# Last attention of a four-layer kernel: scores in float32r on 64-row halves, plain maxima, X summed on TensorE

### What is the reference?

```python
# layer 3, attention: N = 2048 queries, M = 1601 keys, D = 256, H = 16, DK = 16
q = split_heads(x_norm @ Wq.T + bq)      # (16, 2048, 16)
k = split_heads(context @ Wk.T + bk)     # (16, 1601, 16)
v = split_heads(context @ Wv.T + bv)
s = q @ k.T / 4                          # masked keys get a very large negative number
x = x + merge_heads(softmax(s) @ v) @ Wo.T + bo
```

### What does the change do?

Queries and keys are split in two float32r parts (high and rest) instead of three bf16 parts. A head's stack has 48 rows (three products of parts), one row for the mask and two for the negated maximum; heads of even number stand on rows 0 to 63, odd ones on rows 64 to 127, and matmuls of the two halves alternate in the order of work. The maxima are taken on 48 products of 512 keys and four packed leftovers of 4 x 66 keys to a unit, by plain reductions, since the mask is now in the product; VectorE no longer reads the mask. The twelve first maxima run ahead of their unit. The rows of maxima reach the stack by a DMA from ScalarE's copy instead of straight from that copy. Keys and values are computed in F1 and the test of the mask in F2, stored to DRAM and loaded as the attention begins; the separate head stage is gone. The output projection accumulates X in PSUM by a matmul with the identity, and ScalarE copies the sum back to X. The parts not shown are the loads and stores, and the query projection, which follows the shape of the key projection.

```diff
-def ffn_order(ffn, norms, norm):
+def ffn_order(ffn, norms, norm, aside):
 
     out = weave((ffn.rise_steps(0), 0.0, 1.0), (norms.steps(norm, 3), 0.0, 1.0))
     for qb in range(4):
-        parts = [(ffn.fall_steps(qb), 0.0, 1.0)]
+        parts = [(ffn.fall_steps(qb), 0.0, 1.0), (aside[qb], 0.0, 0.9)]
         if qb < 3:
...
+class L3Keys:
...
+    def steps(self):
+        return [(self, "part", p) for p in self.parts] + [(self, "value", (kt,)) for kt in range(KT)]
...
     def tensor(self, e, at, step, key):
+        k, PS = self.k, self.k.PS
+        if step == "part":
+            half, c = key
+            c0, cn = CHUNKS[c]
+            b = self.ring.take(at, ("k3", key))
+            at.wait_ge(self.ld, "all")
+            for hf in range(2):
+                m = e.matmul(PS[:, b, 0:cn], self.wk[:, hf, half * 128:half * 128 + 128], k.ctxT[:, hf, c0:c0 + cn],
+                             start=hf == 0, stop=hf == 1)
+            m.then_inc(*k.pe_proj.up(("k3", *key)))
+        elif step == "value":
+            kt, = key
+            r = KROWS[kt]
+            b = self.ring.take(at, ("v3", kt))
+            for hf in range(2):
+                e.matmul(PS[0:r, b, 0:272], k.ctxT[:, hf, kt * 128:kt * 128 + r], self.wv[:, hf, :], start=hf == 0,
+                         stop=False)
+            e.matmul(PS[0:r, b, 0:272], k.onesf[0:1, 0:r], self.bv[:], start=False, stop=True).then_inc(
+                *k.pe_proj.up(("v3", kt)))
...
+class L3Mask:
...
+    def tensor(self, e, at, step, key):
+        k = self.k
+        if step == "same":
+            c, = key
+            k0, kn = CHUNKS[c]
+            b = self.ring.take(at, ("same", c))
+            for t in range(NT):
+                at.wait_ge(*self.mask.ready(t))
+                m = e.matmul(k.PS[:, b, 0:kn], k.onesb[:], self.mask.mb[:, t, k0:k0 + kn], start=t == 0, stop=t == 15)
+            m.then_inc(*k.pe_misc.up(("same", c)))
...
 class L3Attention:
...
     def max_steps(self, u):
-        return ([(self, "max", (u, h, qt, c)) for h in range(4) for qt in range(4) for c in range(4)]
-                + [(self, "rows", (u,))] + [None] * 4 + [(self, "turn", (u, h)) for h in range(4)])
+        return [(self, "max", (u, pr, qt, c, hh)) for pr in range(2) for qt in range(4) for c in range(3)
+                for hh in (1, 0)] + [(self, "rest", (u, pr, hh)) for pr in range(2) for hh in (1, 0)]
+
+    def rows_steps(self, u):
+        return [(self, "rows", (u,)), None, None, (self, "turn", (u,))]
...
-    def head(self):
-        out = [(self, "load", ())]
-        out += weave(([(self, "part", p) for p in self.firsts], 0.0, 1.0), (self.norms.steps(6, 3), 0.0, 0.9))
-        out += [(self, "stack", (0,)), (self, "stack", (1,))]
-        rest = ([(self, "same", (c, i)) for c in range(4) for i in range(3)] + [(self, "flag", ())]
-                + [(self, "value", (kt,)) for kt in range(KT)] + [(self, "part", p) for p in self.seconds])
-        out += weave((self.max_steps(0), 0.0, 1.0), (rest, 0.0, 0.8))
-        return [s for s in out if s]
-
     def order(self, next_load):
-        out = [(self, "begin", ())]
+        ahead = 12
+        out = [(self, "begin", ()), (self, "load", ())] + self.key_loads(0)
+        out += [(self, "part", (0, 0))] + self.query_loads(0, 0) + [(self, "rows load", ()), (self, "value load", ())]
+        rest = self.norms.steps(6, 3)
+        for c in range(1, 4):
+            rest += [(self, "part", (0, c))] + self.query_loads(0, c)
+        maxima = [s for u in range(16) for s in self.max_steps(u)]
+        out += weave((maxima[:52] + self.rows_steps(0) + maxima[52:52 + ahead], 0.0, 1.0), (rest, 0.0, 0.7))
+        done = 52 + ahead
+        later = []
...
             if u:
-                parts = [(self.divide_steps(u - 1), 0.03, 0.5), (self.project_steps(u - 1), 0.55, 1.0)]
-            slots = [a + b for a, b in zip(slots, [[]] * 5 + spread(weave(*parts), 58) + [[]] * 2)]
+                parts += [(self.divide_steps(u - 1), 0.03, 0.5), (self.project_steps(u - 1), 0.55, 1.0)]
+            if u == 0:
+                parts.append(([(self, "part", (1, c)) for c in range(4)], 0.1, 0.9))
+            if u == 1:
+                parts.append((self.key_loads(1) + [s for c in range(4) for s in self.query_loads(1, c)], 0.0, 1.0))
+            if u in (4, 8):
...
-                                out += [(self, "stack", (u // 4 + 1,))] if u < 12 else next_load
-                    if h == 2:
-                        out += slots[5 * kt + 2]
-                    out.append((self, "score", (u, kt, h)))
-                    out += slots[5 * kt + (0, 1, 3, 4)[h]]
+                for i in range(4):
+                    out.append((self, "score", (u, kt, i // 2, i % 2)))
+                    if done < len(maxima):
+                        step = maxima[done]
+                        out.append(step)
+                        if step[1] == "rest" and step[2][1:] == (1, 0):
+                            later = self.rows_steps(step[2][0])
+                    out += later[:1]
+                    later = later[1:]
+                    done += 1
+                    if i == 1:
+                        out += slots[3 * kt]
+                out += slots[3 * kt + 1]
+                if before:
+                    out.append((self, "attend", before))
+                    if before[1] == KT - 1:
+                        out.append((self, "take", before[:1]))
+                out += slots[3 * kt + 2]
                 before = (u, kt)
         out += [(self, "attend", before), (self, "take", before[:1])]
         return [s for s in out if s]
 
...
+
+    def query_stack(self, e, at, key):
+        k = self.k
...
+        src = self.qd[(0, 0, 1)[blk], g * 64:g * 64 + 64, cs].rearrange("(r h p) n -> h p r n", h=2, p=16)
+        e.dma_start(self.Qs[64 * hh + 16 * blk:64 * hh + 16 * blk + 16, s, :, cs].bitcast(F32), src[hh]).then_inc(
+            *self.query_loaded(g, c)[0].up((g, hh, blk), 16))
...
+            self.query_stack(e, at, key)
+        elif step == "turn":
+            u, = key
+            s, q = u // 4 % 2, slice(u % 4 * 512, u % 4 * 512 + 512)
+            at.wait_ge(k.ac_rows, (3, u))
+            if u > 7:
+                at.wait_ge(k.pe_out, (3, 13 * (u - 8) + 12))
+            for h in range(4):
+                o = 64 * (h % 2) + 49
+                e.dma_start(self.Qs[o:o + 2, s, h // 2, q].bitcast(F32),
...
+            u, pr, qt, c, hh = key
+            g, s, q0, cs = u // 4, u // 4 % 2, u % 4 * 512 + qt * 128, slice(512 * c, 512 * c + 512)
+            rows = slice(64 * hh, 64 * hh + 49)
+            masked = step == "max masked"
             b = ring.take(at, ("max", key))
-            at.wait_ge(self.ld_stack[s], (u // 4, 5))
-            e.matmul(PS[:, b, 0:kn], self.Qs[0:96, s, h, q0:q0 + 128], self.Ks[0:96, s, h, k0:k0 + kn], start=True,
-                     stop=True).then_inc(*k.pe_max.up((3, *key)))
+            at.wait_ge(self.ld_row, "all")
+            at.wait_ge(self.ld_k[s], (g, 1, 2))
+            at.wait_ge(*self.query_loaded(g, u % 4))
+            m = e.matmul(PS[:, b, :], self.Qs[rows, s, pr, q0:q0 + 128], self.Ks[rows, s, pr, cs], start=True,
+                         stop=not masked)
+            if masked:
+                m = e.matmul(PS[:, b, :], k.identb[:], self.mask.mb[:, u % 4 * 4 + qt, cs], start=False, stop=True)
+            m.then_inc(*k.pe_max.up((3, *key)))
+        elif step in ("rest whole", "rest masked"):
+            u, pr, hh = key
+            s, ks = u // 4 % 2, slice(M - 66, M)
+            rows = slice(64 * hh, 64 * hh + 49)
+            masked = step == "rest masked"
+            b = ring.take(at, ("rest", key))
...
+                q0 = u % 4 * 512 + qt * 128
+                ps = PS[:, b, 66 * qt:66 * qt + 66]
+                m = e.matmul(ps, self.Qs[rows, s, pr, q0:q0 + 128], self.Ks[rows, s, pr, ks], start=True,
+                             stop=not masked)
+                if masked:
+                    m = e.matmul(ps, k.identb[:], self.mask.mb[:, u % 4 * 4 + qt, ks], start=False, stop=True)
+            m.then_inc(*k.pe_max.up((3, *key)))
         elif step == "turn":
-            u, h = key
-            b = ring.take(at, ("turn", key))
+            u, = key
...
-            at.wait_ge(*self.mask.ready(NT - 1))
-            at.wait_ge(self.ld_wo, "all")
+                m = e.matmul(PS[:, b, qt * 128:(qt + 1) * 128], self.nm[:, u % 2, qt, :], k.identb[:], start=True,
+                             stop=True)
+            m.then_inc(*k.pe_rows.up((3, u)))
...
-            u, kt, h = key
+            u, kt, pr, hh = key
             s, q = u // 4 % 2, slice(u % 4 * 512, u % 4 * 512 + 512)
             r = KROWS[kt]
             ks = slice(kt * 128, kt * 128 + r)
-            n = 2 * (13 * u + kt) + h // 2
+            n = 2 * (13 * u + kt) + pr
+            rows, ps = slice(64 * hh, 64 * hh + 51), PS[0:r, 2 * (n % 2) + hh, :]
+            masked = step == "score masked"
```

(171 more changed lines are left out.)

359 lines of the change are left out of this document (182 added, 177 removed).

### What did one profiled run look like?

The page is one execution under the profiler, slowest core; times in us unless marked ns, Lnnn a source line. Parts: engine busy times, 40 slices in busy tenths (PEclk is TensorE's granted clock), DMA queues, the critical chain, the costliest instruction groups (busy, mean ns, idle before and its releaser), DMA issues.

```text
span 2968.1 us, 35462 instructions
## 1 busy us (share of the span) xinstructions
PE 2603.2 (88%) x12672; PEld 1254.3 (42%) x12672; DVE 1854.0 (62%) x4857; ACT 1254.8 (42%) x1668; POOL 510.0 (17%) x285
## 2 busy tenths in 40 slices
PE   8999999988587849999889997758999999999978
PEld 3322222223222217786647785523333333333267
DVE  5676777876487673244522536634867787787476
ACT  2333334444164402224311325423655666666753
POOL 0333333433032245000045200000000000000011
PEclk8999999999598879998768998866999999999989
DMA  3000000000200032000032000161003003000032
GB/s 111 1 1 1 1 1 1 1 1 1 98 27 1 1 118 89 1 1 1 1 107 88 23 1 8 35 86 38 1 1 39 1 1 39 1 29 1 1 137 91
DMA packets 44252, 87.80 MB, mean 30 GB/s; under 512 B 5669, under 2 KB 31785, under 8 KB 43049
## 3 DMA queue, kind: packets, MB, share of 16 engines
q1 hardware_dynamic: 44074, 85.52, 10.5%
HBM read 77.74 MB, written 7.77 MB: 29 GB/s over the span
## 4 chain that ended last, share of the span: by engine, by line
PE 55%; DVE 10%; issue 5%; ACT 4%; DMA 2%; SPq 0%; POOL 0%; DVEq 0%; ACTq 0%; POOLq 0%
PE PS L2183 8%; PE PS L1296 6%; PE PS L2138 6%; PE PS L2164 5%; PE PS L913 4%; PE PS L1254 2%; PE PS L1277 2%; PE PS L1278 2%; PE PS L1279 2%; PE PS L895 1%; PE PS L2206 1%; DVE xg L323 1%; PE PS L1080 1%; PE PS L1071 1%; PE PS L372 1%
## 5 line engine op out<-in xcount | busy, mean ns | idle before, releaser
L2326 DVE CUSTOM_DVE_ANT_0 trash<-PS,mb 128x400 bf16<-128x400 f32 (+1 forms) x1024 | 529.4, 573 | 188.6 <-PE PS L2138 187.0
L2267 ACT ACTIVATE P<-PS 128x1024 f32<-128x1024 f32 (+1 forms) x416 | 410.3, 1022 | 246.4 <-PE PS L2164 242.6
L2138 PE MATMUL PS<-Ks,Qs 96*128 96x400 bf16 (+1 forms) x1024 | 341.4, 347 | 47.3 <-DMA Ks<-k_parts 32.7
L681 ACT ACTIVATE P<-PS 128x1024 f32<-128x1024 f32 (+1 forms) x208 | 212.7, 1024 | 317.7 <-PE PS L596 294.8
L2164 PE MATMUL PS<-Qs,Ks 99*128 99x512 bf16 (+1 forms) x832 | 309.5, 387 | 11.9 <-ACT Qs L2253 11.6
L713 DVE TENSOR_REDUCE pm<-PS 128x1 f32<-128x400 f32 (+1 forms) x512 | 264.9, 562 | 75.5 <-PE PS L562 72.8
L2183 PE MATMUL PS<-P,V 128*17 128x512 f32 (+1 forms) x1664 | 257.9, 608 | 2.0 <-ACT P L2267 2.0
L2138 PEld LDWEIGHTS PS<-Ks,Qs 96*128 96x128 bf16 x1024 | 96.6, 98 | 343.1 <-DVE pm L2326 234.5
L609 PE MATMUL PS<-P,V 128*64 128x512 f32 (+1 forms) x832 | 227.5, 625 | 4.9 <-ACT P L681 4.9
L519 POOL TENSOR_TENSOR odd<-odd,P 128x1024 f32<-128x1024 f32 x64 | 164.7, 2573 | 255.8 <-ACT P L681 255.8
L1147 POOL TENSOR_SCALAR mb<-mi 128x1601 bf16<-128x1601 int32 x28 | 157.3, 5618 | 96.6 <-DMA mi<-in_mask 95.7
(11 more groups left out here) (347 smaller groups left out, 4845.2 us busy)
## 6 DMA issues: line engine op xcount, KB each, us to landing
mi<-in_mask SPq DMA_DIRECT2D x32, 800.5 KB, 4.3
We<-in_L_ffn_w SPq DMA_DIRECT2D x16, 1024.0 KB, 7.3
Wg<-gate_rows SPq DMA_DIRECT2D x8, 1024.0 KB, 11.1
Qs<-q_parts SPq DMA_DIRECT2D x24, 256.0 KB, 15.5
Ks<-k_parts SPq DMA_DIRECT2D x24, 200.1 KB, 16.7
q_parts<-T SPq DMA_DIRECT2D x8, 384.0 KB, 2.5
X<-in_x SPq DMA_DIRECT2D x4, 512.0 KB, 8.5
ex<-in_L_ffn_experts SPq DMA_DIRECT2D x8, 256.0 KB, 5.5
```

Source lines behind the costliest of these rows:

```text
L681: e.activation(self.P[0:r, n % 4, :, :], PS[0:r, b:b + 2, :], ACT.Exp, scale=0.125).then_inc(*k.ac_exp.up(("A", n)))
L2138: e.matmul(PS[:, b, 0:kn], self.Qs[0:96, s, h, q0:q0 + 128], self.Ks[0:96, s, h, k0:k0 + kn], start=True, stop=True).then_inc(*k.pe_max.up ...
L2267: e.activation(self.P[0:r, n % 4, :, :], PS[0:r, b:b + 2, :], ACT.Exp, scale=0.25).then_inc(*k.ac_exp.up((3, n)))
L2326: e.tensor_tensor_reduce(k.trash[:, n % 2, 0:kn], PS[:, ring.of(("max", key)), 0:kn], self.mask.mb[:, t, k0:k0 + kn], 1.0, -3.0e38, ALU.ad ...
```

### What were the times without the change?

| | |
|---|---|
| time, median of 3 runs | 2951.6 us (2940.38 to 2952.14) |
| profiled execution, its own time | 2969.89 us |
| its span in the profile | 2968.1 us |
| busy in the span | PE 88%, DVE 62%, ACT 42%, weight loads 42%, POOL 17% |
| mean granted TensorE clock | 0.912 of full speed |
| DMA | 87.80 MB, mean 30 GB/s |

### What happened to the run time?

The edit saved 2.6% of the run time.

The kernel takes 2871.7 us (2864.98 to 2882.72, median of 4), against 2951.9 us (2940.38 to 2953.43, median of 4) before: a ratio of 0.974, 95% interval 0.970 to 0.978. It is 80 us faster, about half of the 155 us forecast, and inside the range.

What follows compares the result with a forecast made beforehand. TensorE set a unit's 47 us before; afterwards TensorE and VectorE would be nearly equal, handing over through three banks. From 2951.6 us, minus 85 (units), minus 105 (head), plus 35 (F1 and F2): about 2797 us, range 2735 to 2880.

Steps and rivals of the forecast that it cites:

- 41.5 us a unit: In the sixteen units of the last attention: each takes 41.5 us after the change, 5.5 less than the 47 before.
- some 85 us for the units: Over all sixteen units of the last attention: 5.5 us saved in each, some 85 us less in total.
- Two engines of like load that hand over through three banks: In a unit: TensorE (some 36 us) and VectorE (36 us), with ScalarE's copies late, will not meet the larger sum.
- About 65 us for the head: Stage before the attention's units: loading stacks, 52 to 64 reductions and first rows leave about 65 of 171 us, 105 less.
- 35 us in F1 and F2: In feed-forward stages F1 and F2: the moved keys, values and mask sums add 35 us, as TensorE has little room.
- The identity adds 2.5 us of TensorE a unit: In a unit's output projection: the four matmuls with the identity add about 2.5 us to TensorE's work.
- The base: Whole kernel before the change: 2951.6 us, the time from which the forecast's savings are subtracted.
- The strongest way to the other side: In the units: float32r halves do not overlap, a unit takes 52 us, the kernel up to 2970 us; slower given 0.04.

### Why the prediction had the right sign and twice the size

**Main cause.** The kernel got 80 us faster because float32r matmuls on the two row halves run at the same time, and because the stage in front of the last attention shrank from 169 to 90 us while the feed-forward stages F1 and F2, which took over its keys, values and mask sums, grew by 34.5. With scores and maxima at full height, so that nothing overlaps, a plain step of a unit (four scores, four maxima, one weighted sum) took 3.05 us instead of 2.69, and the kernel 2962.3 us, 0.5% more than before the change and 91 us more than after it. Some 33 us of the 91 come from steps whose matmuls then alternate in shape, which the change does not have; the other steps, as far as they ran at full clock in both traces, lost 52 us. So 52 to 58 us hang on the overlap. Of the 79 us in front of the attention, 34 are the new form of the work: with keys, values and mask sums put back there the stage took 135 us. The other 45 are the place, and F1 and F2 paid 38 of them. That kernel took 2871.4 us, as long as with the work moved: the attention C2, between F1 and F2, was 18 us longer at a lower clock, and fewer of its units fell to half clock, which returned 17.5.

**Where the 75 us went.** Of the 155 us forecast 80 came. Between the two traces the units fell short of their term by 50 us and the head by 26; everything up to the end of F2 cost 18 less than its term; and 17 are the difference between traces and medians.

**"41.5 us a unit": right for a unit, wrong for sixteen.** Undisturbed units went from 46.0 to 41.6 us. The failed step is the multiplication of the 5.5 us saved by sixteen units, "some 85 us for the units": it took for granted, without a word on the clock, that all units would keep the clock of the kernel before (0.98 in its units). Units 2, 3 and 4 took 54.0, 53.3 and 51.5 us, longer than before the change, at half clock (1.2 GHz) for much of their second halves and 0.78 to 0.82 in the mean. From the first score to the end 35.5 us were saved, against the 85 forecast. With the sixteen one-row bias matmuls left out, which take 10 us themselves, units 2 to 4 took 41.6, 41.6 and 42.8 us and the kernel 2833.4 us. So the dips, with the bias, cost 38 us. The bias alone does not force them: with the bias kept and reductions of 256 columns no unit dipped (units 1 to 4 took 40.6 to 40.8 us), and with it kept and X added on VectorE one unit was far off (51.8 us). What tips the clock stays open.

**"Two engines of like load that hand over through three banks": right.** VectorE's four reductions take 2.48 us of a step of 2.69, TensorE's work about 2.0. The step is the loop of first maximum, its reduction, the freed bank, the fourth maximum, the weighted sum. With reductions of 256 columns, 0.26 us shorter each, the step fell to 2.43 us, by the time the first reduction lost, and not to 2.0.

**"About 65 us for the head": 90.** Two terms were too small. Loading the stacks, put at 10 to 15 us, kept the first maximum waiting until 32 us after the end of F2: the query parts' store landed 10.7 us after its issue beside 2.9 MB of keys and values, and the loads of the mask row and the ones came behind it on ScalarE's queue. The 64 maxima, at 0.68 us each 44 us with no pause, took 57 us at a mean granted clock of 0.53, with TensorE busy for 49.5 of them and VectorE for 42.9.

**"35 us in F1 and F2": right for the two stages; that only 17 show is the clock of a third.** With the moved work in them the two stages took 34.5 us more. C2 between them, with the same work as before, took 18.6 us less, at a granted clock of 0.95 instead of 0.88. With the work moved C2 was short (283 to 291 us) in five traces of six and took the old 309 us in the sixth; what sets its clock is not shown.

**"The identity adds 2.5 us of TensorE a unit": right, and it is a loss.** Each of a unit's four matmuls with the identity, which add X in PSUM, holds TensorE for 0.63 us. With VectorE adding X again, undisturbed units took 39.4 to 39.7 us and the kernel 2834.5 us. VectorE's 64 additions of 0.42 us, 27 us, did not show as added time.

**The base.** The profile of before was 18 us slower than the median I subtracted from, so durations from it can overstate what can be saved; where the 18 us lie, one trace does not show.

**The strongest way to the other side** (halves that do not overlap, 2970 us) did not happen: scores and maxima of the two halves start at the same moment. Without overlap the kernel took 2962.3 us, close to that price, but in part by luck, as some 33 us of it are the steps that alternate in shape.

### What carries over to other kernels?

Before multiplying a saving per unit by the number of units, list the units' lengths and the granted clock by stretch, and ask what the change does to the clock where the mix of work is different. Before reading the cost of moved work out of two traces, look at the stages whose work did not change: here one of them moved by 18.6 us. When two engines exchange buffers through a short ring, cost the loop (first product, its reduction, the freed bank, the next product), not the larger of the two sums. Work in the row halves of TensorE paid here, but neighbours in the order of work had to keep one shape.

### What did the runs show of the hardware?

Alternating matmuls of 51 and 113 rows start 0.43 us apart at full clock and 0.72 us at half clock, against 0.23 us for neighbours of 113 and 115 rows; the kernel with this alternation alone took 3716.7 us. The Trainium skill, "TensorEngine Tiling (Array Packing)", section "Key Properties", says that changing the tiling mode drains TensorE; the wider starts agree, though no run shows the drain itself.

The granted clock can halve while TensorE's busy share is 99% and nothing waits for DMA: it was 0.61 in such a stretch of 30 us, with TensorE busy for 29.8. One and the same unit took 54.0 us at a clock of 0.78, with TensorE busy for 53.3 of them, and 41.6 us at a clock of 1.00, busy for 40.7, when its one-row matmuls (8 of 258 records) were left out. The busy share does not tell the two apart.
